# Computing the last fused weight product transposed on column halves, summing rope on TensorE, and reordering an eight-stage transformer kernel

## The chip, the cores and the metric

The kernel runs on the eight cores of one Trainium2 chip. The time is that of the device, in microseconds, of the slowest core. A core has five engines, each with its own instruction stream: TensorE (PE, matrix products into PSUM banks; its weight loads are shown apart as PEld), VectorE (DVE), ScalarE (ACT), GpSimd (POOL) and SyncE (SP, which issues the transfers). They wait for each other by semaphores.

## The reference: what is computed

The input x is (4, 256, 256), a second input ctx_512 is (4, 256, 64). Each core takes 128 of the 1024 rows of x. Eight stages follow one another, and each adds to x a function of the layer norm of x:

```python
x += xattn0(ln(x), ctx)      # softmax of a layer-normed similarity, 256 x 256
x += moe0(ln(x))             # 16 experts of 176, best 4, and a shared one of 704
x += latent(ln(x), ctx)      # 16 heads, rope on queries and keys
x += ternary(ln(x))          # weights rounded to -1, 0, 1, activations to 8 bits
x += adjacency(ctx, ln(x))   # sigmoid(sim) kept where in the best 30%
x += small_moe(ln(x))        # 8 experts of 16, best 2
x += latent(ln(x), ctx)      # 16 heads, rope on the keys alone
x += moe3(ln(x))             # as moe0, the four weights normed to a sum of 1

# latent:
q   = rope((x @ Wq.T) @ Kq) @ Qr         # per head; the second has no rope here
k   = rope(ctx) @ Kr
y   = softmax(q @ k.T) @ rope(ctx) @ Kv @ Wo.T
# ternary: each of its three products
scale = mean(abs(w)) + eps;  wq = clip(round(w / scale), -1, 1)
# router:
probs = softmax(x @ router.T); top 4 of 16; the gate of the shared one is sigmoid
```

## The kernel before

The code is one function, in which each engine has its own body. The 16 heads are worked on as 8 pairs (PAIRS, the index t) and as 4 groups of four heads (NHG, the index g). The two large FFNs (f = 0 and 1) run over 7 groups (NG) of 512 columns. The stages, by the slowest core's profile, end at 15.8 (first cross attention), 67.4 (first FFN), 128.6 (first latent attention), 153.0 (quantized FFN), 156.2 (adjacency), 173.1 (small experts), 210.7 (second latent attention) and 252.2 us (last FFN).

**Split products.** In the groups of SPLIT the FFN's fp32 weights are cast to a rounded high part on ScalarE (`high`, L1099), and GpSimd or VectorE subtracts it to get the low part (L1283, L1292, L865). PE multiplies the parts (L534); their sum goes through a SiLU on ScalarE, and the router's scores weigh it on VectorE (`router`, L820 to L836; L879).

**Fused weights.** The latent attentions fold weights into one another ahead of use, in `fuse` on PE and a copy of each result on ScalarE. For the second attention (l = 1) a group of four heads has four parts: part 0 makes TF from Qr and Kq (L441), part 1 PF from Kv and Wo (L445), part 2 GF from TF and Kr (L452), part 3 MF from Wq and GF (L457, eight products of 64 columns, with 128x128 blocks of Wq as the weights that are loaded; an fp32 product leaves two records in the trace). The list FUSE_STEPS orders these 16 steps, and the ranges FUSE_NORM to FUSE_QUERIES say behind which instruction of which stage they are issued: at the norm of the quantized FFN, behind its gate and up product (HIDDEN), behind its down product (DOWN), behind the router of the small experts (EXPERTS) and behind their last product (QUERIES). A step waits for the copy of the step it builds on, and for its PSUM bank.

**Dummies.** `keep_clock(n)` issues n // 2 products of 128x256 whose result nobody reads (L417). The numbers WARM_... say how many stand where.

**First attention.** PE, VectorE and ScalarE go through the pairs as a software pipeline: at step t, PE makes the wide queries of pair t, the narrow ones of t - 1, the scores of t - 2, and so on to the output of t - 5. Rope is done on the wide queries: VectorE multiplies them by the cosines and by the sines (L931, L932), GpSimd adds the two results with the halves crossed (L1306), and PE takes the sum through Qr (`narrow`, L610, four products for a pair). VectorE takes the maximum of the scores (L939) and scales the probabilities (L947).

**Quantizing.** In the gaps of the first attention the three matrices of the quantized FFN are prepared, one after the other in the order WQ_ORDER: ScalarE makes the absolute sum (L1170, at the steps MAGNITUDES_AT), PE sums over the partitions (SUMS_AT), VectorE does three operations on each matrix (L912 to L916, at the steps QUANT_AT). The rounded matrices lie in WB, two of them in a slot of the ring for the FFN's weights, which the transfers on SP's queue refill later.

**Transfers.** SP issues the loads in one written order, into rings of four slots, each load waiting for the last reader of what it overwrites.

## Time and profile before

| what | us |
|---|---|
| median of 3 runs | 254.61 (254.1 to 255.01) |
| profiled run, by the device | 255.88 |
| span of its slowest core (core 5) | 254.3 |
| spans of the eight cores | 250.1 to 254.3 |
| PE busy | 212.9 (84%), 1257 instructions |
| PEld busy | 155.1 (61%) |
| VectorE busy | 138.3 (54%) |
| ScalarE busy | 106.5 (42%) |
| GpSimd busy | 65.1 (26%) |
| chain that ended last | PE 66%, VectorE 11%, issue 10%, ScalarE 9% |
| transfers | 41.94 MB, 165 GB/s on the mean |

The page shows one execution, on the slowest of its cores. The chain is followed back from the last instruction, at each step to what released it. PE has by far the largest share of it, but this is a mean over eight stages with different limits, so the windows by stage and the timelines of the rows below say more. PEclk is the TensorE clock that was granted, as a share of full speed. Over the span its mean is 0.913 on the slowest core and 0.906 to 0.932 on all eight; the slices in which it is low lie between 125 and 185 us. PE runs ahead of the other engines in many places, so an engine that is named as busy there is not always late.

### The profile page before, as it was taken

What the parts mean: (1) busy time and instruction counts of PE and PEld (TensorE: products, weight loads), DVE (VectorE), ACT (ScalarE), POOL (GpSimd) and SP (SyncE); (2) the same over time, 40 slices, a digit from 0 to 9 for tenths busy, and PEclk for the clock granted to TensorE, in tenths of its full rate; (3) what the DMA queues carried; (4) which work ended last, traced back from release to release, by engine and by line L of the source; (5) the groups of instructions that cost most, each with busy time, mean ns of one, the idle gap of its engine ahead of it and who ended that gap; (6) DMA issues with size and microseconds to landing.
All of it is one profiled execution on the core that took longest, in us unless ns stands there. A gap on an engine that the chain in (4) does not pass through costs nothing.

```text
span 254.3 us, 4369 instructions; the slowest of 8 cores (250.1 to 254.3 us)
## 1 busy us (share of the span) xinstructions
PE 212.9 (84%) x1257; PEld 155.1 (61%) x1257; DVE 138.3 (54%) x365; ACT 106.5 (42%) x239; POOL 65.1 (26%) x56
## 2 busy tenths in 40 slices
PE   0976989999977799767678697779898988899995
PEld 0553567878765676544454576548555657668884
DVE  2443799575412688987763605023168633785720
ACT  2234856561314455622425222433266531826420
POOL 1015539570002422330000001005207000655500
PEclk9999999999999999999795769555599999999999
DMA  5999999999999999540080900000400400026400
GB/s 94 296 316 347 307 327 307 318 327 325 337 322 330 325 333 254 139 147 0 0 304 30 329 4 0 0 1 3 139 26 4 165 0 3 1 79 211 126 0 21
DMA packets 8615, 41.94 MB, mean 165 GB/s; under 512 B 1104, under 2 KB 1936, under 8 KB 6416
## 3 DMA queue, kind: packets, MB, share of 16 engines
q1 hardware_dynamic: 8592, 41.66, 51.3%
q8 instruction: 11, 0.18, 0.3%
q14 instruction: 12, 0.10, 0.1%
HBM read 41.53 MB, written 0.13 MB: 164 GB/s over the span
## 4 chain that ended last, share of the span: by engine, by line
PE 66%; DVE 11%; issue 10%; ACT 9%; POOL 1%; DMA 1%; DVEq 1%; ACTq 0%; POOLq 0%
PE banks L534 10%; PE banks L552 10%; PE banks L457 5%; PE banks L417 4%; PE banks L445 4%; PE banks L626 3%; PE banks L544 3%; PE banks L656 3%; PE banks L648 3%; PE banks L614 2%; PE banks L585 2%; PE banks L441 2%; PE banks L638 2%; ACT WGr L1099 2%; ACT WORK L1202 1%
## 5 line engine op out<-in xcount | busy, mean ns | idle before, releaser
L534 PE MATMUL banks<-WGr,XTr 128*128 128x512 f32 x144 | 37.3, 409 | 0.1
L534 PEld LDWEIGHTS banks<-WGr,XTr 128*128 128x128 f32 x144 | 27.0, 189 | 6.5 <-issue 0.7
L1313 POOL TENSOR_TENSOR rstd<-vare,minus_half 128x1 f32<-128x1 f32 x9 | 4.9, 548 | 101.5 <-DVE vare L773 94.3
L1099 ACT CAST WGr<-ringGU 128x1024 fp32r<-128x1024 f32 x24 | 24.3, 1047 | 10.3 <-PE banks L534 5.5
L1283 POOL TENSOR_TENSOR WGr<-ringGU,WGr 128x1024 fp32r<-128x1024 f32 x12 | 28.4, 2369 | 0.7 <-ACT WGr L1099 0.4
L552 PE MATMUL banks<-ringD,WORK 128*128 128x256 f32 x112 | 26.2, 379 | 0.0
L1292 POOL TENSOR_TENSOR WGr<-ringGU,WGr 128x512 fp32r<-128x512 f32 x12 | 17.9, 1492 | 26.2 <-ACT WGr L1099 26.2
L1202 ACT ACTIVATE WORK<-banks,WORK 128x256 f32<-128x256 f32 x32 | 14.9, 473 | 20.3 <-DVE WORK L939 19.7
L552 PEld LDWEIGHTS banks<-ringD,WORK 128*128 128x128 f32 x112 | 20.3, 190 | 2.3
L947 DVE TENSOR_SCALAR WORK<-WORK 128x256 f32<-128x256 f32 x32 | 18.5, 579 | 3.4
L1306 POOL TENSOR_TENSOR WORK<-WORK 96x256 f32<-96x256 f32 x16 | 11.5, 740 | 33.9 <-DVE WORK L932 33.9
L939 DVE TENSOR_REDUCE WORK<-banks 128x2 f32<-128x512 f32 x16 | 11.0, 690 | 14.7 <-PE banks L626 13.2
L879 DVE SCALAR_TENSOR_TENSOR WORK<-banks,score,WORK 128x176 f32<-128x176 f32 (+12 forms) x46 | 14.5, 373 | 4.4 <-PE banks L534 2.8
L626 PE MATMUL banks<-keys,queries 64*128 64x256 f32 x64 | 12.3, 459 | 5.4 <-ACT queries L1194 5.2
L865 DVE TENSOR_TENSOR WGr<-ringGU,WGr 128x512 fp32r<-128x512 f32 x10 | 13.4, 1341 | 4.8 <-ACT WGr L1099 4.7
L417 PE MATMUL banks<-keys 128*128 128x256 f32 x42 | 13.9, 473 | 0.0
L457 PE MATMUL banks<-GF,rawA 128*128 128x64 f32 x64 | 11.7, 359 | 2.3 <-ACT GF L1087 2.3
L457 PEld LDWEIGHTS banks<-GF,rawA 128*128 128x128 f32 x64 | 11.4, 271 | 2.8 <-issue 2.7
L638 PE MATMUL banks<-ident,WORK 128*128 128x128 f32 x64 | 10.1, 281 | 3.2 <-DVE WORK L947 2.2
L445 PE MATMUL banks<-rawB 128*64 128x256 f32 x64 | 10.3, 450 | 2.0 <-ACT rotated L1079 2.0
L1164 ACT COPY WORK<-banks 128x512 f32<-128x512 f32 x14 | 8.2, 584 | 9.0 <-PE banks L544 8.9
L656 PE MATMUL banks<-PF,WORK 128*128 128x256 f32 x32 | 11.6, 452 | 0.1
(202 smaller groups left out, 361.1 us busy)
## 6 DMA issues: line engine op xcount, KB each, us to landing
ringGU<-in_w SPq DMA_DIRECT2D x14, 1024.0 KB, 8.6
ringD<-in_w SPq DMA_DIRECT2D x14, 512.0 KB, 10.4
rawB<-in_B SPq DMA_DIRECT2D x4, 960.0 KB, 22.9
rawB<-in_B SPq DMA_DIRECT2D x4, 896.0 KB, 11.7
rawA<-in_A SPq DMA_DIRECT2D x4, 896.0 KB, 13.2
ringGU<-in_w1ffn SPq DMA_DIRECT2D x3, 1024.0 KB, 16.7
rawA<-in_Wq SPq DMA_DIRECT2D x4, 512.0 KB, 9.1
rawA<-in_Kq SPq DMA_DIRECT2D x4, 384.0 KB, 10.1
```

Source lines behind the costliest of these rows:

```text
L417: mm(bank[:, 0:S], keys[:, 0:P], keys[:, :], start=True, stop=True)
L445: last = mm(bank[(q % 2) * C:(q % 2 + 1) * C, (q // 2) * D:(q // 2 + 1) * D], rKv[:, g, q, :], rWo[:, g, q, :], start=True, stop=True)
L457: last = mm(bank[:, (k * HG + q) * C:(k * HG + q + 1) * C], rWq[:, a_slot(l, g), q, k * P:(k + 1) * P], GF[:, q, :], start=True, stop=True)
L534: last = mm(bank[:, :], XTr[:, x, k, :], WGr[:, m % 2, y, w, k * GW:(k + 1) * GW], start=(k == 0 and x + y == 0), stop=(k == KD - 1 and x ...
L552: last = mm(PB[6][:, 0:D], HT[:, n % 2, q * P:(q + 1) * P], ringD[:, ring_slot(f, g), q * D:(q + 1) * D], start=(g == 0 and q == 0), stop= ...
L626: last = mm(score_banks(l, t)[:, e, :], Q2[own, n % 2, :], keys[own, :], start=True, stop=True)
L656: mm(PB[6][:, 0:D], CCT[:, n % 2, :], PF[:, t, :], start=(t == 0), stop=(t == PAIRS - 1)).then_inc(sem("y_done"), 1)
L947: last = v.tensor_scalar(expw(l, t)[:, e, :], expw(l, t)[:, e, :], einv[:, n % 2, e:e + 1], None, ALU.mult)
L1099: sc.copy(WGr[:, m % 2, 0, w, :], ringGU[:, ring_slot(f, g), w * KD * GW:(w + 1) * KD * GW]).then_inc(sem(("gate_high", "up_high")[w]), 1)
L1202: sc.activation(expw(l, t)[:, e, :], score_banks(l, t)[:, e, :], ACT.Exp, bias=nmx[:, n % 2, e:e + 1], accum_out=esum[:, n % 2, e:e + 1]). ...
L1283: g_.tensor_tensor(WGr[:, m % 2, 1, 1, :], ringGU[:, ring_slot(f, g), o:2 * o], WGr[:, m % 2, 0, 1, :].bitcast(F32), ALU.subtract)\
L1292: g_.tensor_tensor(WGr[:, m % 2, 1, 0, GW:2 * GW], ringGU[:, ring_slot(f, g), GW:2 * GW], WGr[:, m % 2, 0, 0, GW:2 * GW].bitcast(F32), ALU ...
```

## The change

- The fused weights of the second attention get a fifth part. Part 3 now multiplies GF (64 columns of it at a time as the loaded weight) with the rows of Wq, 256 columns wide, two heads beside each other on the column halves of PE; ScalarE copies this MFT. Part 4 turns it by four transposes, and ScalarE copies MF as before. The 20 steps are ordered so that a step seldom follows the one that it waits for; the first two (parts 0 and 1 of group 0) are issued in the tail of the first attention.
- The rope sum on GpSimd is taken out. PE adds the two products of VectorE in PSUM, with eight products for a pair instead of four. r1 and r2 have two buffers each.
- The dummies: five products instead of two ahead of the transposes of the second attention's norm, two behind the down product, three instead of one at the hidden values of the small experts, two instead of one at each of the first three pairs, none instead of two in the quantized FFN.
- The quantizing starts one step earlier and takes the matrices in the order 0, 1, 2. The last of its operations moves from step 11 to step 8. Its two matrices in the ring lie in slot 3 instead of slot 2, and their loads alternate with those of the attention's weights.
- The last two fused steps of the first attention move from step 0 to step 1.
- In the first FFN's head ScalarE makes one of the two casts of group 1 ahead of the copy of XT, and the casts of group 2 behind the first SiLU; the tanh of the adjacency moves to group 2. The router picks on the exponentials before they are divided by their sum.

```diff
-WARM_ATTENTION_NORM = (12, 4)
-WARM_QUANTIZED_HIDDEN = 4
-WARM_EXPERTS_HIDDEN = 2
-WARM_FIRST_PAIRS = 2
+WARM_ATTENTION_NORM = (12, 10)
+WARM_DOWN_NORM = 4
+WARM_EXPERTS_HIDDEN = 6
+WARM_FIRST_PAIRS = 4
 WARM_FFN_NORM = 14
-MAGNITUDES_AT = (1, 3, 5)
-SUMS_AT = (2, 4, 6)
-QUANT_AT = ((3, 4, 5), (6, 7, 8), (9, 10, 11))
+MAGNITUDES_AT = (0, 2, 4)
+SUMS_AT = (1, 3, 5)
+QUANT_AT = ((2, 3, 3), (4, 5, 6), (7, 8, 8))
...
-        WB = (rF[:, 2, 1024:2048].bitcast(BF16), rF[:, 2, 0:1024].bitcast(BF16), WBdown[:, :])
+        WB = (rF[:, 3, 1024:2048].bitcast(BF16), rF[:, 3, 0:1024].bitcast(BF16), WBdown[:, :])
...
+        MFT = sb("MFT", [P, HG // 2, D])
...
-        qr = take(8 * P)[0:CH, :].rearrange("p (q e f s) -> p q e f s", q=2, e=2, f=2)
+        r1, r2 = (take(8 * P)[0:CH, :].rearrange("p (q e f s) -> p q e f s", q=2, e=2, f=2) for _ in range(2))
...
-                      [(0, 0), (0, 1), (0, 2), (0, 3), (1, 0), (1, 1), (1, 2), (1, 3), (2, 0), (2, 1), (2, 2), (2, 3), (3, 0), (3, 1), (3, 2), (3, 3)])
+                      [(0, 0), (0, 1)] + [(g + n, part) for g in range(NHG) for n, part in ((0, 2), (1, 0), (0, 3), (1, 1), (0, 4)) if g + n < NHG])
...
-        FUSE_NORM, FUSE_HIDDEN, FUSE_DOWN, FUSE_EXPERTS, FUSE_QUERIES = range(4), range(4, 8), range(8, 13), range(13, 15), range(15, 16)
-        FUSE_BANKS = [((5, 7), (7,))[part] for g, part in FUSE_STEPS[0]] + \
-                     [((5 + 2 * (g % 2),), (7 - 2 * (g % 2),), (5, 7), (5 + 2 * (g % 2),))[part] for g, part in FUSE_STEPS[1]]
-
-        WQ_ORDER = (2, 1, 0)
+        FUSE_DRAIN, FUSE_NORM, FUSE_HIDDEN, FUSE_DOWN, FUSE_EXPERTS, FUSE_QUERIES = range(2), range(2, 7), range(7, 12), range(12, 17), range(17, 19), range(19, 20)
+        FUSE_BANKS = [(5, 7), (7,), (5, 7), (7,), (5, 7), (7,), (5, 7), (6,)] + [(1,), (2,)] + \
+                     [(5, 7), (3,), (4,), (2,), (5,)] + [(5, 7), (0,), (5,), (7,), (5,)] + [(5, 7), (1,), (2,), (3,), (4,)] + [(5, 7), (5,), (7,)]
+
+        WQ_ORDER = (0, 1, 2)
...
+                    elif part == 3:
+                        pe.wait_ge(sem("fuse_copied"), fuse_step(l, g, 2) + 1)
+                        for q in range(HG):
+                            last = mm(bank[(q % 2) * C:(q % 2 + 1) * C, (q // 2) * D:(q // 2 + 1) * D], GF[:, q, :], rWq[:, a_slot(l, g), q, :],
+                                      start=True, stop=True)
                     else:
-                        pe.wait_ge(sem("fuse_copied"), fuse_step(l, g, 2) + 1)
+                        pe.wait_ge(sem("fuse_copied"), fuse_step(l, g, 3) + 1)
                         for k in range(KD):
-                            for q in range(HG):
-                                last = mm(bank[:, (k * HG + q) * C:(k * HG + q + 1) * C], rWq[:, a_slot(l, g), q, k * P:(k + 1) * P], GF[:, q, :],
-                                          start=True, stop=True)
+                            for t in range(HG // 2):
+                                last = tr(bank[:, (2 * k + t) * P:(2 * k + t + 1) * P], MFT[:, t, k * P:(k + 1) * P], ident[:, :])
...
-                        pe.wait_ge(sem("rope_done"), t + 1)
-                        for f in range(2):
-                            for e in range(2):
-                                last = mm(PB[2][e * C:(e + 1) * C, 0:P], RF[:, 2 * t + e, f, :], qr[:, t % 2, e, f, :], start=(f == 0), stop=(f == 1))
+                        pe.wait_ge(sem("rope_read"), t + 1)
+                        for r in range(2):
+                            for f in range(2):
+                                for e in range(2):
+                                    last = mm(PB[2][e * C:(e + 1) * C, 0:P], RF[:, 2 * t + e, f, :], (r1, r2)[r][:, t % 2, e, f ^ r, :],
+                                              start=(r + f == 0), stop=(r + f == 2))
...
+                    if l == 0 and t == 1:
+                        fuse(0, FUSE_FILL)
...
+                    if l == 0 and t == PAIRS + 1:
+                        fuse(1, FUSE_DRAIN)
...
-                keep_clock(WARM_QUANTIZED_HIDDEN)
...
+                keep_clock(WARM_DOWN_NORM)
...
-                link(v.reciprocal(rinv, rsum))
-                link(v.tensor_scalar(pk[:, :], pr[:, 0:E], rinv, None, ALU.mult))
-                remaining(pk[:, :], E, 0, TOPK)
+                v.tensor_scalar(gexp, pr[:, E:EX], 1.0, None, ALU.add)
+                v.reciprocal(rinv, rsum)
+                remaining(pr[:, 0:E], E, 0, TOPK)
+                link(v.tensor_tensor(pk[:, :], pr[:, 0:E], rest[:, :], ALU.subtract))
                 if f == 0:
-                    v.tensor_tensor(score[:, 0:E], pk[:, :], rest[:, :], ALU.subtract)
+                    v.tensor_scalar(score[:, 0:E], pk[:, :], rinv, None, ALU.mult)
                 else:
-                    link(v.tensor_tensor(pk[:, :], pk[:, :], rest[:, :], ALU.subtract))
-                    link(v.tensor_reduce(rsum, pk[:, :], AX.X, ALU.add))
-                    link(v.tensor_scalar(rsum, rsum, 1e-9, None, ALU.max))
-                    link(v.reciprocal(rinv, rsum))
-                    v.tensor_scalar(score[:, 0:E], pk[:, :], rinv, None, ALU.mult)
-                link(v.tensor_scalar(gexp, pr[:, E:EX], 1.0, None, ALU.add))
+                    link(v.tensor_reduce(amax, pk[:, :], AX.X, ALU.add))
+                    link(v.tensor_scalar(amax, amax, rinv, 1e-9, ALU.mult, ALU.max))
+                    link(v.reciprocal(xr, amax))
+                    v.tensor_scalar(score[:, 0:E], pk[:, :], xr, rinv, ALU.mult, ALU.mult)
                 link(v.reciprocal(score[:, E:EX], gexp))
...
-                    if t:
-                        dve.wait_ge(sem("rope_done"), t)
+                    if t >= 2:
+                        dve.wait_ge(sem("qc_done"), t - 1)
                     src = PB[1][0:CH, :].rearrange("p (e f s) -> p e f s", e=2, f=2)
                     bc = lambda ap: ap.unsqueeze(1).to_broadcast([CH, 2, 2, P])
-                    v.tensor_tensor(r1, src, bc(cosq[:, :, :]), ALU.mult)
-                    v.tensor_tensor(r2, src, bc(sinq[:, :, :]), ALU.mult).then_inc(sem("rope_read"), 1)
+                    v.tensor_tensor(r1[:, t % 2], src, bc(cosq[:, :, :]), ALU.mult)
+                    v.tensor_tensor(r2[:, t % 2], src, bc(sinq[:, :, :]), ALU.mult).then_inc(sem("rope_read"), 1)
...
-                        if l == 0 and t in steps:
-                            weights_quantized(WQ_ORDER[n], steps.index(t))
+                        for step, at in enumerate(steps):
+                            if l == 0 and t == at:
+                                weights_quantized(WQ_ORDER[n], step)
...
+                        last = sc.copy(MFT[:, :, :].rearrange("p t d -> p (t d)"), bank[:, :])
...
-                gate_up_high(0, 1)
+                high(0, 1, 0)
...
-                    gate_up_high(0, 2)
+                    sc.activation(gsig, graw, ACT.Tanh, scale=0.5).then_inc(sem("g_ready"), 1)
+                    high(0, 1, 1)
+                    tables_for(ACT.Silu)
+
+                def adjacency():
...
+                    if (f, g) == (0, 0):
+                        gate_up_high(0, 2)
...
+                    if (f, g) == (0, 2):
+                        adjacency()
...
-            def rope():
-                for t in range(PAIRS):
-                    pool.wait_ge(sem("rope_read"), t + 1)
-                    if t >= 2:
-                        pool.wait_ge(sem("qc_done"), t - 1)
-                    for f in range(2):
-                        last = g_.tensor_tensor(qr[:, t % 2, :, f, :], r1[:, :, f, :], r2[:, :, 1 - f, :], ALU.add)
-                    last.then_inc(sem("rope_done"), 1)
```

The order of PE's instructions from the tail of the first attention to the gate and up product of the quantized FFN (L716; L725 after the change), before. A name left of the arrow is where the result goes, the number behind it the shape and the count:

```order
L656 MATMUL banks<-PF,WORK 128x256
L648 MATMUL banks<-WORK,values 64x128 x4
L656 MATMUL banks<-PF,WORK 128x256 x2
L441 MATMUL banks<-rawA,rawB 64x128 x8
L445 MATMUL banks<-rawB 64x256 x4
L452 MATMUL banks<-rawB,rotated 128x64 x4
L457 MATMUL banks<-GF,rawA 128x64 x8
L698 MATMUL banks<-ident,A 128x128 x2
L709 MATMUL banks<-identb,WORK 128x128 x2
L716 MATMUL banks<-ringGU,WORK 128x512 x8
```

The same stretch with the change:

```order
L440 MATMUL banks<-rawA,rawB 64x128 x8
L444 MATMUL banks<-rawB 64x256 x4
L644 MATMUL banks<-ident,WORK 128x128 x4
L654 MATMUL banks<-WORK,values 64x128 x4
L662 MATMUL banks<-PF,WORK 128x256
L654 MATMUL banks<-WORK,values 64x128 x4
L662 MATMUL banks<-PF,WORK 128x256 x2
L451 MATMUL banks<-rawB,rotated 128x64 x4
L440 MATMUL banks<-rawA,rawB 64x128 x8
L455 MATMUL banks<-rawA,GF 64x256 x4
L444 MATMUL banks<-rawB 64x256 x4
L461 MATMUL banks<-ident,MFT 128x128 x4
```

Parts 0 and 1 of group 0 (L441 and L445, now L440 and L444) stand ahead of the last transposes of the probabilities; the eight products of L457 are now four of 256 columns (L455) and four transposes (L461), with a part of another group between the two.

PE's order from the transposes of XN in the small experts (L410) to those of the second attention, before:

```order
L410 MATMUL banks<-ident,XN 128x128 x2
L739 MATMUL banks<-mixing,XT 128x8 x2
L742 MATMUL banks<-mixing,XT 128x128 x2
L445 MATMUL banks<-rawB 64x256 x4
L452 MATMUL banks<-rawB,rotated 128x64 x4
L417 MATMUL banks<-keys 128x256
L747 MATMUL banks<-ident,a 128x128
L749 MATMUL banks<-mixing,a2T 128x256
L457 MATMUL banks<-GF,rawA 128x64 x8
L417 MATMUL banks<-keys 128x256 x2
L410 MATMUL banks<-ident,XN 128x128 x2
```

With the change:

```order
L416 MATMUL banks<-keys 128x256 x2
L409 MATMUL banks<-ident,XN 128x128 x2
L750 MATMUL banks<-mixing,XT 128x8 x2
L753 MATMUL banks<-mixing,XT 128x128 x2
L451 MATMUL banks<-rawB,rotated 128x64 x4
L455 MATMUL banks<-rawA,GF 64x256 x4
L416 MATMUL banks<-keys 128x256 x3
L758 MATMUL banks<-ident,a 128x128
L760 MATMUL banks<-mixing,a2T 128x256
L461 MATMUL banks<-ident,MFT 128x128 x4
L416 MATMUL banks<-keys 128x256 x5
L409 MATMUL banks<-ident,XN 128x128 x2
```

The transposes of the second experts' input (a, L747, now L758) had a part 2 and a part 1 and one dummy row ahead of them and now have a part 2, a part 3 and three dummies; two dummies stand ahead of XN's transposes, and part 3 of the last group behind the experts gave way to four transposes and five dummies.

ScalarE's order at the head of the first FFN, before (L1070 is the copy of XT, L1099 a cast, L1133 and L1134 the router's exponentials, L1151 the SiLU):

```order
L1099 CAST WGr<-ringGU 128x1024 x2
L1070 COPY XT<-banks 128x256
L1131 CAST XTr<-XT 128x256
L1133 ACTIVATE pr,small<-banks,small 128x16
L1134 ACTIVATE pr<-banks 128x1
L1099 CAST WGr<-ringGU 128x1024 x2
L1138 ACTIVATE A<-SIM 128x512
L1139 ACTIVATE small<-WORK 128x1
L1141 ACTIVATE A<-A 128x512
L1151 ACTIVATE WORK<-banks 128x512 x2
L1099 CAST WGr<-ringGU 128x1024 x2
```

With the change:

```order
L1113 CAST WGr<-ringGU 128x1024
L1082 COPY XT<-banks 128x256
L1145 CAST XTr<-XT 128x256
L1147 ACTIVATE pr,small<-banks,small 128x16
L1148 ACTIVATE pr<-banks 128x1
L1150 ACTIVATE small<-WORK 128x1
L1113 CAST WGr<-ringGU 128x1024
L1121 ACTIVATE small<-minus_half 128x1
L1169 ACTIVATE WORK<-banks 128x512
L1113 CAST WGr<-ringGU 128x1024 x2
L1169 ACTIVATE WORK<-banks 128x512
```

One cast moves from ahead of the copy of XT to behind the exponentials, the adjacency's two operations leave this place, and a one-column operation that brings the table of the SiLU in stands there.

## Rows read from the trace of the kernel before

**Rows 1.** Windows by stage: start:end, length, busy us per engine, PEclk, DMA share, GB/s.

```profile
67.40:128.60 61.20, 48.00 (x388) 35.14 (x388) 39.96 (x77) 24.70 (x70) 12.08 (x17) 0.97 0.68 209
128.60:153.00 24.40, 19.73 (x134) 14.36 (x132) 10.77 (x36) 7.89 (x16) 0.55 (x1) 0.72 0.45 166
...
156.20:173.10 16.90, 13.15 (x68) 9.98 (x68) 3.24 (x15) 6.70 (x16) 0.55 (x1) 0.55 0.01 1
173.10:187.00 13.90, 12.96 (x49) 8.98 (x48) 4.25 (x10) 3.39 (x12) 5.37 (x4) 0.56 0.22 75
```

**Rows 2.** Timeline (start, length, engine, line; last what ended the wait): L445, two places.

```profile
140.97 1.03 PE L445 MATMUL banks<-rawB 128*64 128x256 f32 x8
...
165.34 1.98 PE L445 MATMUL banks<-rawB 128*64 128x256 f32 x8
```

**Rows 3.** Timeline of the quantized FFN, hidden values.

```profile
143.74 0.75 DVE L1024 TENSOR_SCALAR WORK<-WORK 128x512 bf16<-128x512 f32 x2
...
144.58 3.65 PE L457 MATMUL banks<-GF,rawA 128*128 128x64 f32 x16 [0.78 <-ACT GF L1087]
...
148.02 2.02 PE L417 MATMUL banks<-keys 128*128 128x256 f32 x4
...
149.83 1.06 PE L725 MATMUL banks<-identb,WORK 128*128 128x128 bf16 x8
```

**Rows 4.** Timeline of the small experts.

```profile
158.12 0.41 DVE L778 TENSOR_SCALAR XN<-X,mv,rstd 128x256 f32<-128x256 f32 x1 [0.80 <-POOL rstd L1313]
...
160.90 0.69 PE L410 MATMUL banks<-ident,XN 128*128 128x128 f32 x2
...
162.86 0.35 ACT L1070 COPY XT<-banks 128x256 f32<-128x256 f32 x1
...
166.86 0.35 DVE L1048 SCALAR_TENSOR_TENSOR a<-a,small,score 128x128 f32<-128x128 f32 x1
...
170.42 0.42 PE L747 MATMUL banks<-ident,a 128*128 128x128 f32 x1
```

**Rows 5.** Timeline of the start of the second attention.

```profile
174.95 1.28 DVE L778 TENSOR_SCALAR XN<-X,mv,rstd 128x256 f32<-128x256 f32 x1 [0.80 <-POOL rstd L1313]
...
177.44 0.64 PE L410 MATMUL banks<-ident,XN 128*128 128x128 f32 x2
```

**Rows 6.** Timeline of the first FFN's head, PE's row from PE's own timeline.

```profile
23.34 2.18 DVE L885 TENSOR_TENSOR XTr<-XT,XTr 128x256 fp32r<-128x256 f32 x1 [5.22 <-ACT XTr L1131]
...
34.91 2.00 ACT L1099 CAST WGr<-ringGU 128x1024 fp32r<-128x1024 f32 x2 [2.65 <-DMA ringGU<-in_w]
...
37.85 2.38 POOL L1283 TENSOR_TENSOR WGr<-ringGU,WGr 128x1024 fp32r<-128x1024 f32 x1
...
39.54 3.14 PE L534 MATMUL banks<-WGr,XTr 128*128 128x512 f32 x12
```

**Rows 7.** Groups by line, first attention: busy us, mean ns, idle before and releaser.

```profile
L610 PE MATMUL banks<-WORK,rotated 96*64 96x128 f32 x64 | 5.3, 283 | 2.4 <-POOL WORK L1306 2.4
...
L947 DVE TENSOR_SCALAR WORK<-WORK 128x256 f32<-128x256 f32 x16 | 10.2, 634 | 1.7
```

**Rows 8.** Timeline of the first attention.

```profile
81.63 1.91 ACT L1170 ACTIVATE MF<-ringGU 128x2048 f32<-128x2048 f32 x1
...
117.91 0.35 DVE L947 TENSOR_SCALAR WORK<-WORK 128x256 f32<-128x256 f32 x1
```

**Rows 9.** Window at the tail of the first attention, columns as above.

```profile
124.00:127.20 3.20, 3.20 (x17) 1.89 (x14) 2.48 (x3) 0.94 (x3) 0.00 (x0) 0.50 0.00 0
```

**Rows 10.** Timeline of the quantized FFN's first block and gate and up product.

```profile
132.37 2.09 PE L457 MATMUL banks<-GF,rawA 128*128 128x64 f32 x16 [0.78 <-ACT GF L1087]
132.65 0.42 DVE L993 TENSOR_SCALAR WORK<-WORK 128x128 bf16<-128x128 f32 x2
...
135.76 3.57 PE L716 MATMUL banks<-ringGU,WORK 128*128 128x512 bf16 x8 [0.65 <-DVE WORK L998]
```

**Rows 11.** Timeline of the last FFN's first down transposes.

```profile
221.74 0.63 PE L544 MATMUL banks<-ident,WORK 128*128 128x128 f32 x4 [1.04 <-DVE WORK L879]
```

39 lines of the change are left out of this document (20 added, 19 removed).

## The prediction

> **What bounds the kernel now.** The head of the profile comes first: the page is that of the slowest of eight cores, with a span of 254.3 us, so the time is that of the core with the worst luck. All terms below are read from this core. The profiled run took 255.88 us by the device, 1.6 more than its span, and the median of the runs shown is 254.61. I add the terms to 255.88 and take off the 1.27 us by which this run lies above the median.
>
> The windows by stage come next [rows 1]. In the first attention the granted clock of TensorE (PE) is 0.97. From 128.6 us to 187 its mean in three stages is 0.72, 0.55 and 0.56, so most of these 58 us run at the lower of the two levels, 1.2 GHz instead of 2.4. The reader should also see there that PE is busy most of the time (19.7 of 24.4 us, 13.2 of 16.9, 13.0 of 13.9). The same eight records of the 128x256 product on L445 take 1.03 us at the higher level and 1.98 at the lower [rows 2]. So these stages are long for two reasons that feed each other: PE has weight products put in front of the work that the stage waits for, and it does them at half speed.
>
> The timelines show where that work makes others late. In the quantized FFN, VectorE has the last quantized half ready at 143.74 + 0.75 = 144.5, but its transposes on PE begin at 149.83, behind L457 (3.65 us) and two dummy products (2.02) [rows 3]. In the small experts XN is ready at 158.5, its transposes begin at 160.90, and the copy of XT at 162.86, 1.3 us after the transposes end; a2 is ready at 167.2, its transpose begins at 170.42 [rows 4]. In the second attention XN is ready at 176.2 and is transposed from 177.44 on [rows 5].
>
> **The change part by part.**
>
> *FFN head (L1099 to L544).* ScalarE now makes one of two casts ahead of the copy of XT: half of a pair that takes 2.0 us [rows 6], so 1.0 us earlier. The router on VectorE is one operation shorter. But group 3 caps the gain: its cast waits for its DMA until 34.91, GpSimd's product on it ends at 37.85 + 2.38 = 40.23, and PE needs that product halfway through the group that starts at 39.54 and lasts 3.14, at 41.1 [rows 6]. The load was issued long before and does not come earlier. Of the 0.9 us of slack I take -0.7, ends 0 and -1.0. The trace shows what could eat it: the subtraction of 128x256 on L885 takes 2.18 us while GpSimd works [rows 6]. The Trainium skill (SBUF — State Buffer, Who interferes with whom, on the ports that VectorE and GpSimd share) says that the pair is held by one of them for a whole instruction and that the other waits. By that rule the router's subtraction, which now meets GpSimd's 2.4 us product instead of running after it, waits it out, and this term would be 0.
>
> *First attention.* GpSimd's sum of the two rope products goes, PE sums them in PSUM with eight products for a pair instead of four. The 64 records on L610 cost 5.3 us in all; they double, so PE gets 5.3 us more. VectorE gets some back: its sixteen scalings on L947 take 10.2 us [rows 7], and one takes 0.35 where GpSimd has nothing to add [rows 8], so 10.2 - 16 x 0.35 = 4.6 us. PE's waits for GpSimd on L610 are 2.4 us in all [rows 7] and go. Both engines are near full (PE 48.0 of 61.2 us, VectorE 40.0 [rows 1]), so the pairs go from bound by VectorE to bound by PE, and laid out pair by pair the last row maximum comes at about 120 us as now. The first pair starts 1 us later, since the absolute sum of the first matrix (1.91 us on ScalarE [rows 8]) now stands ahead of the copies for the last fused group. The gain is in the tail: the maximum no longer waits for a quantizing step (-1), and PE keeps its clock there, where it now has 0.50 from 124.0 to 127.2 [rows 9], so that half of 3.2 us goes (-1.6). The two weight products moved there (L441 and L445 of group 0) cost 2 us of PE and two copies of ScalarE; beside the wait for the last softmax I leave 0.3 of it on the path. Sum: +1.0 - 1.0 - 1.6 + 0.3 = -1.3. Ends: +2 if the doubled products show in full on half of the pairs, -4 if VectorE stayed the bound and all its savings came out.
>
> *Quantized FFN.* The weight products of a group change from L457's sixteen records (3.65 us at 1.2 GHz) to eight records like L445 (1.98, or 1.03 at 2.4 GHz [rows 2, 3]) and four transposes (0.6, or 1.2), and they stand so that each waits for a copy made while another product runs. At the higher level a block of five steps is 0.7 + 1.0 + 1.0 + 1.0 + 0.6 = 4.3 us, at the lower about 8.3. PE now ends the first block at 134.46, 1.4 us after the quantized input (133.07) [rows 10]; two of its steps move into the attention's tail, so that it ends first: -1.4. The gate and up product (L716, 3.57 at 1.2 GHz [rows 10]) takes 1.8 at 2.4 GHz; since VectorE follows it, -1.5. The second block then ends before the hidden values are quantized, and the 5.3 us between 144.5 and 149.83 go, with 0.3 behind them. What is late next is VectorE's own chain, which stays. Sum -8.5 with the clock up; with the clock down through the whole stage the second block still ends 2.7 us after VectorE, and the sum is -3.2. I take -7.5, near the upper end, because four of these five products are dense on PE and one fall of the clock costs only the block that hides under VectorE.
>
> *Norm before the small experts.* Five steps and two dummies: 4.3 + 0.9 = 5.2 us, or 8.3 + 1.8 = 10.1. XN comes 5.5 us after the quantized FFN ends (153.0). So with the clock up PE is there in time (-2.4), and the table load ahead of the copy of XT, which now sits in front of it for 1.3 us, is done: -3.7. With the clock down PE is late by 4 and the term is +1.6. PE has little to do just ahead of this block, so I expect half of it at the lower level: -2.3.
>
> *Hidden of the small experts.* One fused product, then three dummies instead of one. At the higher level the transpose of a2 comes 1.4 us earlier, the dummies now being what it waits for; at the lower 0.7 later. I take -0.7.
>
> *Start of the second attention.* Four transposes and five dummies (2.2 us, or 4.5) instead of sixteen records and two dummies; XN comes 3.1 us after the stage's start (173.1), so with the clock up PE is there first (-1.2), and the first three pairs, which now run at 0.56, lose their 2.7 us; their second dummy costs 0.3 each. Together -3.0 with the clock up, +1.5 with it down. I take -2.2.
>
> *Last FFN.* The router's chain is shorter by three small operations of 0.15 to 0.23 us and their gaps; PE idles 1.04 us for it now [rows 11]. -0.8, ends 0 and -1.0.
>
> Sum: -0.7 - 1.3 - 7.5 - 2.3 - 0.7 - 2.2 - 0.8 = -15.5. 255.88 - 15.5 = 240.4, and less 1.27 this is 239.1 at the median. The slowest of eight cores is rarely one that had the middle of the road everywhere, so I add one microsecond: **240**.
>
> **Rivals.**
> 1. The dummies don't hold the clock on every core, and the slowest falls back in two of the three stages. For it speaks that the clock fell after stretches in which PE still looked busy (13.2 of 16.9 us at 0.55 [rows 1]). Then the middle terms are nearer to half: -0.7 - 1.3 - 5.5 + 0 + 0 - 0.5 - 0.8 = -8.8, which gives 245.8 at the median.
> 2. Slower than before. The dummies themselves: 8 of them stand between 128.6 and 187 now, 16 afterwards, each 1.0 us at the lower level (2.02 for two [rows 3]). If the clock stays at 1.2 GHz all through, PE is the bound of these stages and eight more cost 8 us; the moved weight products give 2 back, the cheaper ones 2 and the other stages 2.8. That is +1.2, or 255.8. It decides once the granted clock from 128.6 to 187 is below 0.6. Against it: in the quantized FFN no dummy is left, and the 5.3 us wait is shorter even so.
> 3. The first attention becomes PE's: +2 in place of -1.3, so 243.3. PE's 5.3 us more are certain, VectorE's savings are too; only their order decides.
> 4. The shared ports eat the first term: 240.7, inside the forecast.
>
> **How the numbers follow.** Forecast with rivals 3 and 4 (235 to 244.5): 0.60. Rival 1 (244.5 to 251): 0.25. Better than that (below 235, all terms at their good ends, 231): 0.05. Rival 2: 0.07. No change within 0.3% (253.85 to 255.37), about what this kernel's measurement can tell: 0.03. Faster 0.90, same 0.03, slower 0.07. The range for 8 in 10 is 235 to 249: 0.05 lies below, and of the rest 0.14 above.
>
> **What would show it.** Right: granted clock over 0.85 between the end of the first attention and the first pairs of the second; the transposes of the quantized hidden begin within 0.5 us of VectorE's last step; the transposes of XN in the small experts follow it within 0.5 us and no table load stands ahead of XT; the first attention about as long as now, with PE and not GpSimd as what ScalarE waits for. Wrong: a clock of 0.5 in the small experts (rival 1 or 2), a first attention over 63 us (rival 3), or a new wait of ScalarE's copies for the moved group 0.

## The result and the profile after

The changed kernel takes 240.55 us (median of four runs, 239.25 to 240.91) against 254.59 before; the ratio is 0.944, with an interval of 0.940 to 0.948. The forecast was 240, range 235 to 249. The total came out, but not by all of the steps it was added up from.

The profiled run took 239.25 us, its slowest core (core 4) 237.6. A stage ends where VectorE writes X, so the length of each stage can be read on all eight cores of a profiled run. Medians of the eight cores, in us, read to about 0.1, the last column with the terms on record:

| stage | before | after | difference | predicted |
|---|---|---|---|---|
| first FFN | 51.6 | 51.0 | -0.6 | -0.7 |
| first attention | 60.7 | 57.1 | -3.6 | -1.3 |
| quantized FFN | 22.9 | 15.6 | -7.3 | -7.5 |
| small experts | 16.9 | 13.6 | -3.3 | -2.3 - 0.7 |
| second attention | 36.6 | 34.4 | -2.2 | -2.2 |
| last FFN | 41.5 | 41.3 | -0.2 | -0.8 |

The first cross attention and the adjacency kept their 15.9 and 3.3 us. The differences add up to -17.2, against -15.5 on record. The two profiled runs lie 16.6 us apart (255.88 and 239.25), but the medians only 14.0, since the profiled run before was 1.3 above its median and the one after 1.3 below. So it is partly luck that the forecast misses the median by only 0.6 us: the steps gave more than was forecast.

A median can hide two groups of cores. The 22.9 us of the quantized FFN before lie between four cores at 21.2 to 21.5 us and four at 24.2 to 25.9. After the change all eight take 15.5 to 16.6.

The windows of core 4 after the change (first attention, quantized FFN, small experts, second attention; columns as in [rows 1]):

```profile
67.00:125.50 58.50, 52.31 (x474) 39.61 (x472) 35.71 (x77) 25.69 (x72) 0.55 (x1) 0.97 0.84 250
125.50:142.20 16.70, 13.78 (x119) 8.67 (x120) 10.78 (x36) 9.06 (x18) 0.55 (x1) 0.90 0.37 125
...
145.50:159.90 14.40, 10.91 (x46) 7.63 (x45) 3.20 (x14) 6.08 (x14) 0.55 (x1) 0.64 0.00 1
159.90:194.20 34.30, 30.06 (x203) 19.98 (x202) 19.23 (x53) 16.80 (x53) 10.21 (x7) 1.00 0.18 63
```

The clock, 0.72 before in the quantized FFN, is now 0.90 on this core (0.93 to 1.00 on the others), and 0.95 to 1.00 in the second attention, which had 0.56 in its first 14 us [rows 1]. In the small experts it is still low: 0.64 here, 0.64 to 0.91 on the other cores, against 0.52 to 0.56.

The timeline of the quantized FFN on core 4, against [rows 3, 10]:

```profile
131.37 2.94 PE L725 MATMUL banks<-ringGU,WORK 128*128 128x512 bf16 x7 [1.04 <-DVE WORK L1010]
...
138.72 0.76 DVE L1036 TENSOR_SCALAR WORK<-WORK 128x512 bf16<-128x512 f32 x2
...
139.29 0.72 PE L734 MATMUL banks<-identb,WORK 128*128 128x128 bf16 x8 [0.57 <-DVE WORK L1036]
```

The transposes of the quantized hidden values (L725 before, L734 now) begin at 139.29, between VectorE's two halves; before they began 5.3 us after the second on the slowest core, 5.1 to 5.3 on four cores and 2.3 to 2.8 on the other four. PE waits for VectorE here now, on all eight cores. The stage began at 125.5, so the gate and up product starts 5.8 us into it, against 7.1 before.

The timeline of the small experts and of the start of the second attention, core 4, against [rows 4, 5]:

```profile
147.32 0.41 DVE L789 TENSOR_SCALAR XN<-X,mv,rstd 128x256 f32<-128x256 f32 x1 [0.80 <-POOL rstd L1328]
...
147.88 0.41 PE L409 MATMUL banks<-ident,XN 128*128 128x128 f32 x2 [1.49 <-DVE XN L789]
148.38 0.37 ACT L1082 COPY XT<-banks 128x256 f32<-128x256 f32 x1 [0.39 <-PE banks L409]
...
152.50 0.35 DVE L1060 SCALAR_TENSOR_TENSOR a<-a,small,score 128x128 f32<-128x128 f32 x1
...
152.88 1.98 PE L455 MATMUL banks<-rawA,GF 128*64 128x256 f32 x8 [0.79 <-ACT GF L1099]
...
154.79 2.93 PE L416 MATMUL banks<-keys 128*128 128x256 f32 x6
...
157.51 0.42 PE L758 MATMUL banks<-ident,a 128*128 128x128 f32 x1
...
163.18 0.41 PE L409 MATMUL banks<-ident,XN 128*128 128x128 f32 x2 [1.24 <-DVE XN L789]
```

From XN ready to XT copied it was 4.7 us and is 1.0 on this core and five others; on the other two (0 and 6) the table load still stands ahead of the copy and PE waits 1.90 us for it. But the input of the last product (a) is ready at 152.85 and is transposed only at 157.51, behind a weight product and three dummies at 1.2 GHz: 4.7 us late, where it was 3.2 late before.

In the first attention (groups by line, core 4, against [rows 7]) GpSimd's part is gone:

```profile
L615 PE MATMUL banks<-WORK,rotated 96*64 96x128 f32 x128 | 8.7, 278 | 0.0
...
L958 DVE TENSOR_SCALAR WORK<-WORK 128x256 f32<-128x256 f32 x16 | 5.6, 353 | 1.7
```

VectorE's scalings fell from 10.2 to 5.6 us, the 4.6 that were predicted; PE's narrow products rose from 5.3 to 8.7 instead of 10.6.

### The profile page after: what moved, and what is told of

It is laid out like the page before. It is cut to its first block, busy times and chain, and to the rows that moved or that the text cites. A ratio compares the mean times of both kernels' runs of the same rounds, so it can differ in the third digit from the quotient of the medians.

```text
span 237.6 us, 4474 instructions; the slowest of 8 cores (233.6 to 237.6 us)
## 1 busy us (share of the span) xinstructions
PE 204.7 (86%) x1320; PEld 148.9 (63%) x1321; DVE 134.2 (56%) x364; ACT 108.7 (46%) x244; POOL 54.2 (23%) x40
## 4 chain that ended last, share of the span: by engine, by line
PE 58%; DVE 12%; DMA 11%; issue 7%; ACT 5%; SPq 3%; POOL 1%; DVEq 1%; ACTq 0%; POOLq 0%
DMA ringGU<-in_w 11%; PE banks L555 11%; PE banks L537 9%; PE banks L416 4%; PE banks L632 4%; PE banks L662 3%; PE banks L589 3%; PE banks L644 3%; PE banks L654 3%; PE banks L547 3%; PE banks L601 3%; PE banks L620 2%; PE banks L615 2%; PE banks L515 1%; PE banks L444 1%
## 5 line engine op out<-in xcount | busy, mean ns | idle before, releaser
L555 PE MATMUL banks<-ringD,WORK 128*128 128x256 f32 x112 | 27.1, 389 | 0.0
L1316 POOL TENSOR_TENSOR WGr<-ringGU,WGr 128x512 fp32r<-128x512 f32 x12 | 18.4, 1536 | 24.4 <-ACT WGr L1113 24.4
L555 PEld LDWEIGHTS banks<-ringD,WORK 128*128 128x128 f32 x112 | 21.1, 197 | 2.5
L950 DVE TENSOR_REDUCE WORK<-banks 128x2 f32<-128x512 f32 x16 | 11.1, 691 | 13.6 <-PE banks L632 11.9
L958 DVE TENSOR_SCALAR WORK<-WORK 128x256 f32<-128x256 f32 x32 | 14.0, 439 | 3.8 <-DVE WORK L957 0.5
L416 PE MATMUL banks<-keys 128*128 128x256 f32 x58 | 15.9, 420 | 0.0
L877 DVE TENSOR_TENSOR WGr<-ringGU,WGr 128x512 fp32r<-128x512 f32 x10 | 11.5, 1146 | 4.5 <-ACT WGr L1113 4.5
L632 PE MATMUL banks<-keys,queries 64*128 64x256 f32 x64 | 11.8, 444 | 2.4 <-ACT queries L1216 2.4
L416 PEld LDWEIGHTS banks<-keys 128*128 128x128 f32 x58 | 11.7, 210 | 2.3 <-issue 0.8
L644 PE MATMUL banks<-ident,WORK 128*128 128x128 f32 x64 | 10.1, 280 | 2.7 <-DVE WORK L958 1.6
L1186 ACT COPY WORK<-banks 128x512 f32<-128x512 f32 x14 | 8.2, 585 | 8.7 <-PE banks L547 8.7
L547 PE MATMUL banks<-ident,WORK 128*128 128x128 f32 x56 | 9.1, 287 | 3.2 <-ACT WORK L1186 2.4
L662 PE MATMUL banks<-PF,WORK 128*128 128x256 f32 x32 | 11.1, 429 | 0.1
L547 PEld LDWEIGHTS banks<-ident,WORK 128*128 128x128 f32 x56 | 6.9, 146 | 6.1 <-issue 5.0
L1232 ACT COPY WORK<-banks 128x512 f32<-128x512 f32 x16 | 9.5, 592 | 2.7 <-PE banks L644 2.7
```

The costliest lines, as they stand in the source:

```text
L416: mm(bank[:, 0:S], keys[:, 0:P], keys[:, :], start=True, stop=True)
L547: last = tr(PB[4][:, q * P:(q + 1) * P], hid[:, n % 2, q * P:(q + 1) * P], ident[:, :])
L555: last = mm(PB[6][:, 0:D], HT[:, n % 2, q * P:(q + 1) * P], ringD[:, ring_slot(f, g), q * D:(q + 1) * D], start=(g == 0 and q == 0), stop= ...
L632: last = mm(score_banks(l, t)[:, e, :], Q2[own, n % 2, :], keys[own, :], start=True, stop=True)
L644: last = tr(PB[7][:, (k * 2 + e) * P:(k * 2 + e + 1) * P], expw(l, t)[:, e, k * P:(k + 1) * P], ident[:, :])
L662: mm(PB[6][:, 0:D], CCT[:, n % 2, :], PF[:, t, :], start=(t == 0), stop=(t == PAIRS - 1)).then_inc(sem("y_done"), 1)
```

## The experiments

Each is the changed kernel with one thing put back or moved, except the first and the last two. Stage times are medians of eight cores, read to about 0.1 us. The edits are shortened; `...` marks what is left out.

### Dummies alone, and without them

The kernel before, with the new counts of dummies alone:

```diff
-WARM_ATTENTION_NORM = (12, 4)
-WARM_QUANTIZED_HIDDEN = 4
-WARM_EXPERTS_HIDDEN = 2
-WARM_FIRST_PAIRS = 2
+WARM_ATTENTION_NORM = (12, 10)
+WARM_QUANTIZED_HIDDEN = 0
+WARM_DOWN_NORM = 4
+WARM_EXPERTS_HIDDEN = 6
+WARM_FIRST_PAIRS = 4
...
+                keep_clock(WARM_DOWN_NORM)
```

> The kernel before with nothing but the new counts of dummy products. Theory A (the dummies hold the clock only where PE's work is also dense, and the cheaper weight products are needed for the big stage): the small experts and the start of the second attention get some of the gain, the quantized FFN, which loses its two dummies, at most 2 us; total 250 to 254 us. Rival B (the dummies alone carry the clock, and the clock is the gain): the quantized FFN, small experts and second attention come near 15.6, 13.6 and 34.4 us as with the whole change, total 242 to 246 us. Rival C (dummies cost PE time where the clock stays low): 256 to 260 us.

Measured: 251.4 us, ratio 0.987 (0.979 to 0.996). Quantized FFN 21.2 us, small experts 14.1 on the median (13.0 to 19.3), second attention 34.4. Theory A holds in the total and in the quantized FFN. In the other two stages rival B was nearer: the second attention got its whole gain, the small experts most of theirs on the median, though two cores stayed at 19.3. One core's windows (core 3, small experts and second attention) show why the second attention is done with: its clock is 1.00 from the dummies alone.

```profile
153.80:167.80 14.00, 11.45 (x78) 9.02 (x78) 3.14 (x15) 6.17 (x15) 0.55 (x1) 0.88 0.01 2
167.80:202.20 34.40, 31.39 (x216) 21.38 (x215) 19.40 (x54) 17.23 (x53) 10.22 (x7) 1.00 0.18 62
```

The changed kernel with the old counts:

```diff
-WARM_ATTENTION_NORM = (12, 10)
-WARM_DOWN_NORM = 4
-WARM_EXPERTS_HIDDEN = 6
-WARM_FIRST_PAIRS = 4
+WARM_ATTENTION_NORM = (12, 4)
+WARM_DOWN_NORM = 0
+WARM_EXPERTS_HIDDEN = 2
+WARM_FIRST_PAIRS = 2
```

> The changed kernel with the old counts of dummies (two ahead of the second attention, one at the experts' hidden values, one at each of the first three pairs, none behind the down product). Theory A: the quantized FFN stays at 15.6 us (no dummy stands in it), the small experts are within 1 us of 13.6 because the three dummies there run at half clock and cost as much as they hold, the second attention loses 1 to 2 us; total 241 to 243 us. Rival B (the dummies carry the clock): small experts above 15.5 and second attention above 36.5 us, total 245 us or more. Rival C (dummies only cost): total below 240 us.

Measured: 241.04 us, ratio 0.948 (0.938 to 0.959). Quantized FFN 15.6, small experts 13.0 (0.6 less than with them), second attention 36.2 (1.8 more). Theory A again: the dummies carry the second attention. What they do in the small experts is not clear from this run (11.8 to 15.6 us without them, 13.0 to 14.4 with them). The quantized FFN does not need those put back here; its own two stay out in this run.

### The form and the order of the last weight product

Its old form, in the interleaved order and with the moved steps:

```diff
-for n, part in ((0, 2), (1, 0), (0, 3), (1, 1), (0, 4))
+for n, part in ((0, 2), (1, 0), (0, 3), (1, 1))
...
-FUSE_EXPERTS, FUSE_QUERIES = range(17, 19), range(19, 20)
+FUSE_EXPERTS, FUSE_QUERIES = range(14, 15), range(15, 16)
...
-            last = mm(..., GF[:, q, :], rWq[:, a_slot(l, g), q, :])    # then transposes
+            last = mm(..., rWq[:, a_slot(l, g), q, k * P:(k + 1) * P], GF[:, q, :])
```

> The changed kernel with the last weight product as it was: eight products of 64 columns on blocks of Wq, no transposes; everything else, the interleaved order and the moved steps too, as changed. Theory A (the product's PE time sets when the two blocks of the quantized FFN end): each group costs 2.09 us instead of 1.03 and 0.63 at full clock, so the quantized FFN takes 1 to 2 us more and the small experts and second attention up to 1 us more; total 242 to 245 us. Rival B (order and moved steps are the gain, the form of the product does not matter since it is hidden): within 0.7 us of 240.55. Rival C (denser columns hold the clock): the granted clock falls in the quantized FFN, which then takes over 18.5 us; total 246 us or more.

Measured: 237.42 us, ratio 0.934 (0.924 to 0.943): about 3 us less than the whole change, which no theory expected (the intervals of the two ratios still touch, so the stages decide). The quantized FFN takes the same 15.6 us; the small experts take 10.0 instead of 13.6. So the new form is not what shortened the quantized FFN, and elsewhere it costs. Theories A and C fall, B is right on the quantized FFN and wrong on the rest. The timeline of the small experts (core 0), with a ready at 149.43 and its transpose close behind it:

```profile
149.08 0.35 DVE L1056 SCALAR_TENSOR_TENSOR a<-a,small,score 128x128 f32<-128x128 f32 x1
...
149.90 0.42 PE L754 MATMUL banks<-ident,a 128*128 128x128 f32 x1
```

This run had changed two things there: with four parts to a group, the last product stands behind the experts, no longer between a and its transpose. The next run moves it alone, in the new form:

```diff
-FUSE_EXPERTS, FUSE_QUERIES = range(17, 19), range(19, 20)
+FUSE_EXPERTS, FUSE_QUERIES = range(17, 18), range(18, 20)
```

> The changed kernel with the last group's part 3 (four products of 256 columns) moved from ahead of the transpose of the small experts' hidden values to behind their last product; the form of the product stays the new one. Theory A (what made the small experts 10.0 us with the old form was that its last product stood behind, not the form): 10 to 11 us instead of 13.6, the second attention 34.4 to 36 us; total 237 to 239 us. Rival B (the old form keeps the clock up, the place is nothing): the small experts stay above 12.5 us.

Measured: 237.53 us, ratio 0.938 (0.933 to 0.943). Small experts 11.3, 0.3 above theory A's range, second attention 35.0. The place is worth 2.3 of the 3.6 us. The last 1.3 go with the form. The clock of this stage is 0.70 on five of eight cores here, and 0.83 or 1.00 on six with the old form. What PE did before it differs. The old product takes 2.0 us on it (sixteen records), the new one with its transposes 1.7, so PE is done earlier and then waits longer for XN. This run and then the run with the old form, both on core 0:

```profile
145.52 0.41 PE L409 MATMUL banks<-ident,XN 128*128 128x128 f32 x2 [1.51 <-DVE XN L789]
```

```profile
144.59 0.41 PE L409 MATMUL banks<-ident,XN 128*128 128x128 f32 x2 [0.69 <-DVE XN L785]
```

With the new form PE waits 1.49 to 1.51 us on six cores, with the old one 0.69 on all eight. The other two cores of this run have a clock of 0.95 and still take 11.0 and 11.1 us: there ScalarE's copy of XT comes late, behind the copies of the fused steps and a table load, and PE waits 1.90 us for it. That the longer wait is what lowers the clock is read from the traces; no run changes it alone.

The five steps of each place in a row instead of interleaved:

```diff
-for n, part in ((0, 2), (1, 0), (0, 3), (1, 1), (0, 4))
+for n, part in ((0, 2), (0, 3), (0, 4), (1, 0), (1, 1))
```

> The changed kernel with the same five steps in each place, but in an order in which each step follows the one it waits for (parts 2, 3, 4 of a group, then 0 and 1 of the next). Theory A (the interleaving hides ScalarE's copies): each block gets two waits for a copy of 0.8 to 1.0 us, so quantized FFN and small experts take 1 to 3 us more in all, and the idle gaps may let the clock fall; total 241.5 to 245 us. Rival B (VectorE's chain hides the blocks anyway): within 0.7 us of 240.55.

Measured: the quantized FFN takes 17.2 us (1.6 more) and the small experts 14.3; its total is too scattered for a verdict (239.6 to 245.7 us). So theory A is seen in the stage, and the comparison of the totals is inconclusive.

### What stands in the tail of the first attention

The two weight products back at the norm:

```diff
-FUSE_DRAIN, FUSE_NORM, ... = range(2), range(2, 7), ...
+FUSE_DRAIN, FUSE_NORM, ... = range(0), range(0, 7), ...
```

> The changed kernel with the two weight products of group 0 back at the norm of the quantized FFN instead of the tail of the first attention. Theory A (the move lets the first block end before the quantized input): the quantized FFN takes 1 to 2.5 us more than 15.6 and the first attention 0 to 0.4 us less than 57.1; total 241.5 to 243 us. Rival B (the block stands beside VectorE's norm and quantizing anyway, at full clock): within 0.5 us in both.

Measured: 241.7 us, ratio 0.954 (0.948 to 0.960). Quantized FFN 16.7 (1.1 more, theory A), but the first attention 58.9: 1.8 more, not less. PE's timeline (core 0) and the windows behind it:

```profile
119.44 1.09 PE L644 MATMUL banks<-ident,WORK 128*128 128x128 f32 x4 [3.51 <-DVE WORK L958]
```

```profile
117.00:120.40 3.40, 0.96 (x4) 0.72 (x4) 1.16 (x5) 1.67 (x6) 0.00 (x0) 0.66 0.85 222
120.40:123.80 3.40, 3.40 (x20) 2.04 (x19) 0.00 (x0) 0.85 (x2) 0.00 (x0) 0.50 1.03 255
```

PE waits 3.51 us for the last softmax, and the products behind it run at 1.2 GHz. The two moved products fill 1.9 us of that wait. In the changed kernel (core 0) it is

```profile
120.25 0.63 PE L644 MATMUL banks<-ident,WORK 128*128 128x128 f32 x4 [1.63 <-DVE WORK L958]
```

and the clock of the stage is 1.00 on seven of eight cores instead of 0.94 to 0.97.

### The parts of the first attention

GpSimd's sum put back:

```diff
-for r in range(2): ... mm(PB[2], RF[...], (r1, r2)[r][:, t % 2, e, f ^ r, :])
+mm(PB[2], RF[...], qr[:, t % 2, e, f, :])          # qr: GpSimd's sum, 16 additions
```

> The changed kernel with GpSimd's sum of the two rope products put back: PE takes four products for a pair, VectorE waits for GpSimd. Theory A (VectorE bound the pairs, and the sum on GpSimd slowed its scalings and made PE wait): the scalings of the first attention go from 0.35 us back to 0.6 us on the mean, and the last row maximum comes 2 to 3 us later, so the first attention takes 59 to 60 us instead of 57.1; total 242.5 to 243.5 us. Rival B (the gain of the pairs is from the earlier quantizing and the moved fill steps, PE's extra products eat what VectorE saves): 56.5 to 57.7 us, total within 0.7 us of 240.55.

Measured: 244.2 us, ratio 0.958 (0.955 to 0.962). The first attention takes 62.0 us, the last row maximum comes 55.2 us after the stage's start instead of 50.4. Theory A's sign, and more than its range in the stage and in the total. The groups of this run (core 7):

```profile
L1330 POOL TENSOR_TENSOR WORK<-WORK 96x256 f32<-96x256 f32 x16 | 11.5, 739 | 35.9 <-DVE WORK L943 35.9
...
L958 DVE TENSOR_SCALAR WORK<-WORK 128x256 f32<-128x256 f32 x16 | 10.1, 633 | 1.7
```

The scalings are back at 10.1 us. This run also puts back PE's wait for GpSimd and the single buffers of the two rope products, so its 4.8 us are the price of all of these together.

Quantizing at the old steps:

```diff
-MAGNITUDES_AT, SUMS_AT = (0, 2, 4), (1, 3, 5)
-QUANT_AT = ((2, 3, 3), (4, 5, 6), (7, 8, 8))
+MAGNITUDES_AT, SUMS_AT = (1, 3, 5), (2, 4, 6)
+QUANT_AT = ((3, 4, 5), (6, 7, 8), (9, 10, 11))
```

> The changed kernel with the quantizing at the old steps (absolute sums at steps 1, 3, 5, the last of VectorE's operations at step 11). Theory A (VectorE's quantizing in the tail delays the last maximum and its work is the same wherever it stands): the first attention takes 0.5 to 1.5 us more. Rival B (the early absolute sum delays the first pair, so the old place is the better one): the first pair comes 1 us earlier, and the attention takes 0 to 1 us less. Rival C: it does not matter, 57.1 within 0.3 us.

Measured: 237.37 us, ratio 0.934 (0.931 to 0.937); first attention 55.7, 1.4 less. That is B's sign without its reason: the first maximum comes at the same 14.7 to 14.8 us. VectorE's timeline (core 5) shows the last maximum and the third matrix:

```profile
114.60 0.69 DVE L950 TENSOR_REDUCE WORK<-banks 128x2 f32<-128x512 f32 x1 [0.24 <-DVE ringGU L927]
...
117.18 1.28 DVE L923 TENSOR_SCALAR ringGU<-ringGU,wstat 128x2048 f32<-128x2048 f32 x1
118.56 1.23 DVE L925 TENSOR_SCALAR ringGU<-ringGU 128x2048 f32<-128x2048 f32 x1
119.90 1.23 DVE L927 TENSOR_SCALAR WBdown<-ringGU 128x2048 bf16<-128x2048 f32 x1
```

At the old steps the third matrix's 3.7 us stand behind the last maximum, where VectorE only waits. At the new ones they stand ahead of it, and the last maximum waits for the third matrix instead of the second (changed kernel, core 0):

```profile
115.86 1.23 DVE L927 TENSOR_SCALAR WBdown<-ringGU 128x2048 bf16<-128x2048 f32 x1
117.32 0.69 DVE L950 TENSOR_REDUCE WORK<-banks 128x2 f32<-128x512 f32 x1 [0.24 <-DVE WBdown L927]
```

The total fell by more than this stage gained, while the quantized FFN (16.0) and the small experts (14.3) were a little longer, so the stage is the safer measure.

The last two fused steps back at step 0:

```diff
-    if l == 0 and t == 1: fuse(0, FUSE_FILL)      # ahead of narrow
+    if l == 0 and t == 0: fuse(0, FUSE_FILL)      # behind queries
```

> The changed kernel with the last two fused steps of the first attention back at step 0, ahead of the first narrow queries. Theory A (they delay the first pair by two products and two copies): the first row maximum comes 0.9 to 2 us later, and the attention takes 0.5 to 1.5 us more than 57.1. Rival B (the first pair waits for VectorE's rope, the steps stand in that wait): within 0.3 us.

Measured: 239.22 us, ratio 0.941 (0.937 to 0.944). The first maximum comes 0.9 us later and the stage takes 58.0: theory A in the stage. The total does not show it, since its slowest core also depends on where the clock falls.

### The router

The old router:

```diff
-remaining(pr[:, 0:E], E, 0, TOPK)                                # picks on exponentials
+link(v.tensor_scalar(pk[:, :], pr[:, 0:E], rinv, None, ALU.mult))
+remaining(pk[:, :], E, 0, TOPK)
```

> The changed kernel with the old router on VectorE (the exponentials are divided before the picking). Theory A (in the last FFN the shorter chain ran into GpSimd's product, which holds VectorE's last scaling for 1 us, so most of the three operations' gain was lost): the last FFN takes 0.1 to 0.4 us more than 41.3, the first FFN the same within 0.3 us because its third group waits for its load. Rival B (the shorter chain is worth its 0.5 to 0.8 us, and something else was given back in the last FFN): 0.6 us or more.

Measured: 241.23 us, ratio 0.949 (0.944 to 0.954). Last FFN 41.5 against 41.3, first FFN 51.3 against 51.0: theory A. The first attention was 0.3 us longer as well, which the router cannot explain, so 0.3 us in a stage is about what such a comparison can be trusted with.

### A version that is better than both

The last product in its old form and the quantizing at its old steps, together:

```diff
-for n, part in ((0, 2), (1, 0), (0, 3), (1, 1), (0, 4))
+for n, part in ((0, 2), (1, 0), (0, 3), (1, 1))
...
-QUANT_AT = ((2, 3, 3), (4, 5, 6), (7, 8, 8))
+QUANT_AT = ((3, 4, 5), (6, 7, 8), (9, 10, 11))
```

> The changed kernel with both parts put back that cost time by themselves: the last weight product in its old form (four parts, its last one behind the experts) and the quantizing at the old steps. Theory A (the two savings are in different stages and add): first attention 55.7, quantized FFN 15.6 to 16.1, small experts 10.0, second attention 34.4 us, total 235 to 236.5 us. Rival B (late quantizing shifts the clock's falls into the following stages and takes the second saving back): 237 to 239 us.

Measured: 235.1 us, ratio to the kernel before 0.925 (0.919 to 0.931), below the changed kernel's interval. First attention 55.7, quantized FFN 15.6, small experts 9.4, second attention 35.2 (four cores at 34.4, four at 36.0). Theory A, but for 0.8 us in the second attention. The window of the small experts (core 0) has the full clock in a stage that had 0.55:

```profile
141.30:150.70 9.40, 6.83 (x46) 4.87 (x42) 3.16 (x15) 5.33 (x13) 0.55 (x1) 1.00 0.00 1
```

The same with the dummies of the small experts moved ahead of XN:

```diff
-WARM_DOWN_NORM = 4
-WARM_EXPERTS_HIDDEN = 6
+WARM_DOWN_NORM = 10
+WARM_EXPERTS_HIDDEN = 2
```

> The kernel of the run before with the dummies of the small experts moved ahead: five products instead of two behind the quantized FFN's down product, one instead of three ahead of the transpose of the hidden values. Theory A (dummies hold the clock only where PE would idle, and cost where the next work is ready): the small experts take 0.3 to 1 us less, at a granted clock of 0.9 or more there. Rival B (the three dummies are what keeps the clock up for the start of the second attention): the second attention takes 1 to 3 us more than 34.4. Rival C (five products make XN's transposes late): the small experts take 0.5 us more.

Measured: 236.19 us, ratio 0.931 (0.927 to 0.935), which is not told apart from the run before. Small experts 10.5 (1.1 more), second attention 37.8 (2.6 more than in the run before, 3.4 more than the 34.4 that was named). Theory A falls, rivals B and C both hold. The five products made XN's transposes late: XN is ready at 143.88 and they begin at 144.48, the products having just ended (core 4). With one product instead of three PE then waits for the hidden values, and behind that wait its clock is down:

```profile
149.46 0.45 PE L754 MATMUL banks<-ident,a 128*128 128x128 f32 x1 [1.53 <-DVE a L1056]
151.40 3.51 PE L456 MATMUL banks<-GF,rawA 128*128 128x64 f32 x16
```

The same sixteen records took 1.89 us in the run before (core 0). The windows of the two stages:

```profile
141.60:152.10 10.50, 7.75 (x45) 5.77 (x42) 3.16 (x14) 5.85 (x13) 0.55 (x1) 0.83 0.00 1
152.10:189.90 37.80, 34.70 (x218) 24.38 (x218) 19.19 (x54) 16.70 (x53) 10.22 (x7) 0.91 0.16 57
```

## Why the prediction was right, and where it was not

**FFN head.** Right in size on the median and in its cap: group 3's products start 23.15 us after the stage's start (39.13 on core 4) instead of 23.76, its cast waiting for its load until 34.51. The cores lie further apart than before, though, at 50.2 to 53.7 us against 51.5 to 51.8. The port rival is there too, without an effect on the end; what is held up is not the subtraction that it named (0.18 us), but the scaling behind it. The timeline (core 4) of the router's scaling of 16 elements, in the first and in the last FFN:

```profile
25.69 2.34 POOL L1307 TENSOR_TENSOR WGr<-ringGU,WGr 128x1024 fp32r<-128x1024 f32 x1 [2.65 <-ACT WGr L1113]
...
25.93 2.14 DVE L840 TENSOR_SCALAR score<-pk,small 128x16 f32<-128x16 f32 x1
...
39.13 3.13 PE L537 MATMUL banks<-WGr,XTr 128*128 128x512 f32 x12
...
201.32 1.30 POOL L1316 TENSOR_TENSOR WGr<-ringGU,WGr 128x512 fp32r<-128x512 f32 x1 [5.31 <-ACT WGr L1113]
...
201.60 1.06 DVE L845 TENSOR_SCALAR score<-pk,small 128x16 f32<-128x16 f32 x1
```

Both scalings end with GpSimd's product. The Trainium skill (SBUF — State Buffer, Who interferes with whom) says that a tensor_scalar of VectorE can take the port pair that it shares with GpSimd, and that whoever issues second is blocked for the whole instruction. The trace agrees: 2.14 and 1.06 us here.

**Last FFN.** The step "three small operations and their gaps" was mis-sized: -0.8 on record, -0.2 measured and 0.2 when the old router is put back. The shorter chain brings its last scaling earlier into GpSimd's product (1.06 us instead of 0.77 before), and PE's wait for it only fell from 1.04 to 0.79 us. The prediction had looked for this in the first FFN alone.

**First attention.** The step that failed is the pair-by-pair layout with "the last row maximum at about 120 as now". It came 50.4 us after the stage's start, instead of 53.2. That the pairs would go over to PE was right. The windows of the pairs, before (core 5) and after (core 0), columns as in [rows 1]:

```profile
82.00:120.00 38.00, 30.52 (x257) 22.10 (x258) 30.75 (x60) 18.61 (x54) 10.13 (x14) 1.00 0.69 205
```

```profile
81.00:117.00 36.00, 33.75 (x320) 25.34 (x322) 29.85 (x62) 17.44 (x52) 0.00 (x0) 1.00 0.79 225
```

PE is busy 33.75 of 36.0 us, where it was 30.52 of 38.0, and after the change the chain that ended last runs over PE alone from 95.9 to 112.8 us (core 0). What was mis-sized is what this costs: PE's doubled products took 3.4 us and not 5.3. VectorE's saving was sized to a tenth (4.6 us), and with GpSimd's sum put back the last maximum comes 4.8 us later; how much of this is VectorE's alone no run shows. Two smaller terms had the wrong sign. The first pair was to come 1 us later for the absolute sum; it came 0.9 earlier, since the fused steps left its way, and the absolute sum costs it nothing. And "the maximum no longer waits for a quantizing step (-1)" was a misreading of the order: the last maximum waits for a quantizing step as before, and the third matrix, which was behind it, is ahead of it now, which costs 1.4. The lines before (core 5):

```profile
120.17 0.69 DVE L939 TENSOR_REDUCE WORK<-banks 128x2 f32<-128x512 f32 x1 [0.24 <-DVE ringGU L916]
...
122.75 1.28 DVE L912 TENSOR_SCALAR ringGU<-ringGU,wstat 128x2048 f32<-128x2048 f32 x1
```

The parts don't add up (-4.8, -0.9 and +1.4 would give -4.3 at the last maximum, -2.8 was measured): each was measured with the others in place. The term of the tail, -1.6 by the clock, was 1.3 where the clock fell before (8.0 us from the last maximum to the end on core 5 and three others, 6.7 on the other four and on seven after the change). In the changed kernel the moved products, costed at +0.3, are what holds it: without them the tail is longer than 6.7 on all eight cores.

**Quantized FFN.** -7.3 for -7.5, but not for the reason on record. The cheaper products were to end the two blocks in time and, being dense, to hold the clock; with the old form the stage takes the same 15.6 us at a clock of 1.00. What the runs show in its place: the interleaved order (1.6), the two steps moved out (1.1), and the wait of 5.3 us, which is gone in each of these runs (with the steps in a row 0.3 us of it is left on six cores, 2.0 on two). How much of the rest is the clock and how much the two dummies taken out is not settled; taken out alone, with the other counts new, they gave 1.7. The size was luck in part: the term was read from the slowest core, which went from 24.3 to 15.5 us, more than the good end of -8.5, and four cores had only about half of that wait to lose.

**Small experts.** The sum is right, -3.3 for -3.0, out of two steps that were off. The norm gained 3.7 on core 4, its end for the clock up, where -2.3 was taken. The hidden values lost 1.5 us on core 4 where -0.7 was taken. The prediction said that one fused product stands there; the order on record shows two, and the second is the one that the run with the moved product takes out for 2.3 us.

**Second attention.** -2.2 for -2.2, and by the dummies, as both runs on them show.

**Rivals.** The first (the clock falls back in two of three stages) was half right: in the small experts it stays low. So the sign "granted clock over 0.85 between the end of the first attention and the first pairs" was wrong there, and so was "the first attention about as long as now" (3.6 us shorter). ScalarE's exponentials there still wait for VectorE's maxima (10.2 us in the pairs on core 0, 16.0 before on core 5) and not for PE. The second (dummies cost time) happened in one place, the three at the hidden values: 2.93 us at 1.2 GHz in front of work that was ready.

## What to carry over

Before a weight product is put under a wait, read in the order what else stands between the wait's end and the work it is for; a product that can go behind that work should, and this was worth more here than any cheaper form of it. When a step is moved earlier on an engine, ask what it now stands ahead of: idle time in a tail was the better place here for work that nothing waits for. Check a bundle of edits piece by piece even when the sum comes out, since here two of its pieces, the last product and the early quantizing, cost 5 us together.

## What the hardware showed that was not expected

A leaner product can be the slower one: the new form spends 1.7 us of PE instead of 2.0 on a group, PE then waits 1.5 us instead of 0.7 for XN, and the granted clock of the small experts is 0.70 instead of 0.83 to 1.00 on most cores (11.3 against 10.0 us, the products standing in the same place). And with GpSimd's additions of 0.74 us in the stage VectorE's scalings took 0.63 us on the mean instead of 0.35, so that taking the additions out gave 4.6 us of VectorE, more than the 2.4 that PE had waited for GpSimd.
